# The normaliser look-up of a graph layer's message pass: a table of 64 rows by 98 columns instead of 128 by 49

### Which function is being tuned?

```python
z = leaky_relu(proj_s[src] + proj_t[dst])
e = z @ W_attn.T
m = segment_max(e, src);  e_exp = exp(e - m[src])
denom = segment_sum(e_exp, src)          # one number for each of 6250 source nodes
alpha = e_exp / denom[src]               # looked up again for each edge
msg = feature[src] * alpha[:, None]
agg = segment_sum(msg, dst)              # then @ W_fc.T + b_fc
```

### Which lines change?

The table is split by the low 6 bits: 64 rows by 98 columns, the reciprocal of 1/denom's sums at once, and it lies twice over each other, in partitions 0 to 63 and 64 to 127. Two edge tiles are looked up from the two row halves of TensorE, their results go to two PSUM banks. The bytes are broadcast as two rows of half the length to 64 partitions each, so one-hots are half as wide. The store of the bytes in the first stage is cut into twice as many DMAs; the score pass adds 64's share of the low bits to the upper part (`wide_places`). The wait of `look` on `s_lk3` is for one half later.

```diff
+    LOW = P // 2
+    SIDES = P // LOW
+    WIDE = SIDES * NT
+    BYTES = SIDES * HALF // 4
...
-                    by_place = lo_rows[0, b * P * P:(b * P + n) * P].rearrange("(k j g c) -> j k g c", j=HALF // GROUPS_W, g=GROUPS_W, c=P)
+                    by_side = lo_rows[0, b * P * P:(b * P + n) * P].rearrange("(k s j g c) -> j s k g c", s=SIDES, j=HALF // GROUPS_W, g=GROUPS_W // SIDES, c=P)
                     for j in range(HALF // GROUPS_W):
-                        sp.dma_start(by_place[j, :, :, :], lo_f[j:n:HALF // GROUPS_W, b, :]).then_inc(s_edges, 16)
+                        for s in range(SIDES):
+                            sp.dma_start(by_side[j, s, :, :, :], lo_f[s * HALF // GROUPS_W + j:n:SIDES * HALF // GROUPS_W, b, :]).then_inc(s_edges, 16)
...
+        def low_columns(k):
+            return (looked_up(k) + SIDES - 1) // SIDES * P
+        def low_bytes(k):
+            by_side = lo_rows[0, k * HALF * P:(k + 1) * HALF * P].rearrange("(s c) -> s c", s=SIDES)[:, 0:low_columns(k)]
+            return by_side.unsqueeze(1).to_broadcast([SIDES, LOW, low_columns(k)])
+        tab_wide = count_i[:, 0:WIDE].bitcast(F32)
...
+                    for side in range(SIDES):
+                        for part in range(SIDES):
+                            pe.matmul(psum[side * LOW:(side + 1) * LOW, 0, P + part * HIS:P + (part + 1) * HIS], turned_sum[:, part * LOW:(part + 1) * LOW], join,
+                                      start=True, stop=True, tile_position=(0, side * LOW))
...
+                    def wide_places(first, last):
+                        wait(v, s_hot, 3 * (last // HALF))
+                        low, high = attr[:, 2, first:last], attr[:, 1, first:last]
+                        dve.then(v.tensor_scalar(low, low, LOW - 0.5, float(NT), ALU.is_gt, ALU.mult))
+                        dve.done(v.tensor_tensor(high, high, low, ALU.add))
...
+                    parts = psum[:, 0, P:P + SIDES * HIS].rearrange("p (s n) -> p s n", s=SIDES)[:, :, 0:NT]
+                    dve.done(v.tensor_scalar(tab_wide.rearrange("p (s n) -> p s n", s=SIDES), parts, 1.0 / BIG, None, ALU.max))
                     dve.then(v.tensor_copy(tab_sum[:, :], psum[:, 0, 0:NT]))
+                    dve.done(v.reciprocal(tab_wide, tab_wide))
...
+        def look_psum(u):
+            return psum[:, LOOK_BANK[u % SIDES], u // SIDES * WIDE:(u // SIDES + 1) * WIDE]
...
                     def lows(k):
                         if k < HALVES:
                             wait(sp, s_loT, k - R3 + 1)
-                            n = looked_up(k) * P
-                            sp.dma_start(lo_row[k % R3][:, 0:n], lo_rows[0, k * HALF * P:k * HALF * P + n].partition_broadcast(P)).then_inc(s_lor[k % R3], 16)
+                            sp.dma_start(lo_row[k % R3][:, 0:low_columns(k)], low_bytes(k)).then_inc(s_lor[k % R3], 16)
...
                     def look(k):
                         h = k % 2
                         wait(pe, s_loT, k + 1)
-                        wait(pe, s_lk3, k - 1)
+                        wait(pe, s_lk3, k)
                         for u in range(looked_up(k)):
-                            mm = pe.matmul(psum[:, LOOK_BANK[h], u * NT:(u + 1) * NT], lo_hotT[h][:, u * P:(u + 1) * P], tab_sum[:, :],
-                                           start=True, stop=True)
+                            side, i = slice(u % SIDES * LOW, (u % SIDES + 1) * LOW), u // SIDES
+                            mm = pe.matmul(look_psum(u), lo_hotT[h][side, i * P:(i + 1) * P], tab_wide[side, :], start=True, stop=True,
+                                           tile_position=(u % SIDES * LOW, 0))
                         mm.then_inc(s_look, 1)
...
                     def lows(k):
                         h = k % 2
-                        n = looked_up(k) * P
+                        n = low_columns(k)
                         wait(v, s_lor[k % R3], 16 * (k // R3 + 1))
                         wait(v, s_look, k - 1)
-                        v.tensor_scalar(lo_hotT[h][:, 0:n], lo_row[k % R3][:, 0:n], row_id[:, :], None, ALU.is_equal).then_inc(s_loT, 1)
+                        v.tensor_scalar(lo_hotT[h][:, 0:n], lo_row[k % R3][:, 0:n], row_low, None, ALU.is_equal).then_inc(s_loT, 1)
...
-                            dve.done(v.scalar_tensor_tensor(out=sel[:, u, :], in0=count[:, 0:NT], scalar=attr[:, 1, HALF * k + u:HALF * k + u + 1],
-                                                            in1=psum[:, LOOK_BANK[h], u * NT:(u + 1) * NT], op0=ALU.is_equal, op1=ALU.mult,
+                            dve.done(v.scalar_tensor_tensor(out=sel[:, u, :], in0=count[:, 0:WIDE], scalar=attr[:, 1, HALF * k + u:HALF * k + u + 1],
+                                                            in1=look_psum(u), op0=ALU.is_equal, op1=ALU.mult,
                                                             accum_out=rsum_e[h][:, u:u + 1]))
```

More of the change, by code:

```diff
@@ L426, in _ @@
                 sp.wait_ge(s_zt, 16 * 6)
-                sp.wait_ge(s_edges, 16 * (8 + 2 * (FULL_B + 1)))
+                sp.wait_ge(s_edges, 16 * (8 + BYTES * (FULL_B + 1)))
                 for r in range(PROJ):
@@ L502, in edge_bytes @@
                         dve.done(v.tensor_copy(raw_f, raw_e))
-                        dve.done(v.tensor_scalar(raw_lo, raw_e[:, 0, :, :], P - 1, None, ALU.bitwise_and))
+                        dve.done(v.tensor_scalar(raw_lo, raw_e[:, 0, :, :], LOW - 1, None, ALU.bitwise_and))
                     elif n == 1:
@@ L516, in edge_block @@
                     if b == 0:
-                        v.wait_ge(s_edges, 16 * (8 + 2 * (FULL_B + 1)))
+                        v.wait_ge(s_edges, 16 * (8 + BYTES * (FULL_B + 1)))
                         dve.done(v.memset(attr[:, 0, ET:EC], PAD_NODE))
@@ L938, in graph_transformer_kernel @@
         row_shift = m.take(1)
-        lo_hotT = [m.take(HALF * P) for _ in range(2)]
-        sel = m.take(HALF, NT)
+        lo_hots_all = m.take(2 * HALF // SIDES * P)
+        lo_hotT = [lo_hots_all[:, h * HALF // SIDES * P:(h + 1) * HALF // SIDES * P] for h in range(2)]
+        sel = m.take(HALF, WIDE)
+        row_low = m.take(1)
         rsum_e = [m.take(HALF) for _ in range(2)]
         wide_alpha = [m.take(HALF) for _ in range(2)]
+        mixed = m.take(DC, D)
+        logits = m.take(G, NE)
+        expos = m.take(G, NE)
+        tmp = m.take(G, NE)
         xs = m.take(XS, D)
         hT = m.take(H_RING, D)
-        mixed = m.take(DC, D)
         bias_all = m.take(D)
@@ L951, in graph_transformer_kernel @@
         scratch_b = m.take(G)
-        logits = m.take(G, NE)
-        expos = m.take(G, NE)
         chosen = m.take(NE, G + 1)
@@ L956, in graph_transformer_kernel @@
         carry = m.take(NE, G + 1)
-        tmp = m.take(G, NE)
         stats = m.take(6)
@@ L979, in graph_transformer_kernel @@
         m = Arena(w3T[:, :, :].rearrange("p c j -> p (c j)"), DC * 3 * D)
-        lo_row = [m.take(HALF * P // 4).bitcast(U8) for _ in range(R3)]
+        lo_row = [m.take(HALF // SIDES * P // 4).bitcast(U8) for _ in range(R3)]
         def looked_up(k):
             return HALF if k < EARLY else keep_of(k)
+        def low_columns(k):
[4 more added lines that the diff above has]
+        tab_wide = count_i[:, 0:WIDE].bitcast(F32)
         s_rows = [sem(f"rows_in{i}") for i in range(PASS)]
@@ L1395, in _ @@
                         if k == HALVES - 3:
+                            wide_places(0, HALF * (k + 1))
                             wait(v, s_kst[(HALVES - 4) % RING], 16 * ((HALVES - 4) // RING + 1))
@@ L1399, in _ @@
                                 dve.done(v.memset(same_head[q * DH:(q + 1) * DH, q * DH:(q + 1) * DH], 1.0 / N))
+                    wide_places(HALF * (HALVES - 2), ET)
                     dve.wait()
@@ L2324, in _ @@
                     dve.done(v.memset(xs[0:32, 0, :], 0.0))
+                    for side in range(SIDES):
+                        rows_s = slice(side * LOW, (side + 1) * LOW)
+                        dve.done(v.tensor_scalar(row_low[rows_s, :], row_id[rows_s, :], -float(side * LOW), None, ALU.add))
                     dve.wait()
@@ L2383, in _ @@
                     route.wait()
-                    chunk_table(v, dve, Arena(lo_hotT[0], HALF * P))
+                    chunk_table(v, dve, Arena(lo_hots_all, 2 * HALF // SIDES * P))
                 with v.Else():
@@ L2802, in graph_transformer_kernel @@
             LAST_PIECE = len(PIECES) - 2
-            ROWS_AT = [*[16 * (len([c for c in range(LAST_PIECE + 1) if c % 2 == i and c != 2]) + (LAST_PIECE % 2 == i)) for i in range(2)], 16 * 4, 16 * 4, 16 * 6, 16 * (8 + 2 * (FULL_B + 1))]
+            ROWS_AT = [*[16 * (len([c for c in range(LAST_PIECE + 1) if c % 2 == i and c != 2]) + (LAST_PIECE % 2 == i)) for i in range(2)], 16 * 4, 16 * 4, 16 * 6, 16 * (8 + BYTES * (FULL_B + 1))]
             def rows_of(c):
```

### What does the profiler show before the change?

One profiled execution on the slowest core, in us unless ns is written; L12 is line 12 of the kernel. 1 busy time (PEld: TensorE's weight loads), 2 busy tenths in 40 slices (PEclk: granted clock), 3 DMA queues, 4 the chain that ended last, 5 costly groups with the idle time before them and its releaser, 6 DMA issues. The chain is left out here.

```text
span 2104.8 us, 44477 instructions
## 1 busy us (share of the span) xinstructions
PE 1825.8 (87%) x11807; PEld 1297.6 (62%) x11807; DVE 1496.7 (71%) x6667; ACT 772.6 (37%) x3715; POOL 1164.9 (55%) x1187
## 2 busy tenths in 40 slices
PE   7896888888888888888788789999999499999996
PEld 3464555555555555555455555666666399999996
DVE  7865888887887787878787667888788533433343
ACT  5564454544443444444444201111121133333332
POOL 0033777777777777777777466666555322223222
PEclk9998998998998888999999779999899699999998
DMA  7876888888898988888888698999988566655650
GB/s 234 258 241 187 253 259 246 260 250 250 274 279 267 279 271 270 272 271 273 271 271 265 142 332 297 319 331 322 319 302 291 196 220 195 207 195 195 203 179 26
DMA packets 294754, 524.88 MB, mean 249 GB/s; under 512 B 57616, under 2 KB 206514, under 8 KB 294364
## 3 DMA queue, kind: packets, MB, share of 16 engines
q1 hardware_dynamic: 220364, 297.73, 43.5%
q0 software_dynamic: 74128, 224.16, 35.0%
HBM read 404.15 MB, written 121.21 MB: 250 GB/s over the span
## 5 line engine op out<-in xcount | busy, mean ns | idle before, releaser
L333 POOL DMA_INDIRECT pool_mem<-node_tab,edges x592 | 582.7, 984 | 339.8 <-issue 173.7
L1805 POOL DMA_INDIRECT main<-node_tab,edges x230 | 230.3, 1001 | 186.5 <-PE psum L1975 110.2
L1135 PE MATMUL psum<-main 32*128 32x258 f32 x1568 | 217.1, 469 | 73.6 <-DVE main L1263 72.9
L1145 PE MATMUL psum<-pool_mem,ident 128*128 128x258 f32 x592 | 196.7, 461 | 36.2 <-DMA pool_mem<-node_tab,edges 36.1
L1039 ACT ACTIVATE main<-score_all,neg_max 128x8 f32<-128x8 f32 x98 | 29.6, 302 | 524.8 <-DVE neg_max L1294 516.2
L333 POOL DMA_INDIRECT main<-node_tab,edges x192 | 186.7, 972 | 58.5 <-issue 56.7
L2839 POOL DMA_INDIRECT out_dram<-pool_mem x56 | 56.9, 1016 | 281.1 <-DVE pool_mem L2936 281.1
L2869 PEld LDWEIGHTS psum<-pool_mem,main 128*128 128x128 f32 x1792 | 210.3, 193 | 3.3 <-issue 0.5
L2869 PE MATMUL psum<-pool_mem,main 128*128 128x128 f32 x1792 | 210.6, 276 | 0.1
L1168 PE MATMUL psum<-wkvT,main 128*128 128x512 f32 x392 | 199.8, 635 | 11.1 <-ACT main L1049 10.8
L1045 ACT ACTIVATE main<-main 128x64 f32<-128x64 f32 x784 | 197.9, 334 | 23.8 <-DVE main L1308 23.5
(11 more groups left out here) (285 smaller groups left out, 3484.1 us busy)
## 6 DMA issues: line engine op xcount, KB each, us to landing
main<-in_L_ffn_w_dram SPq DMA_DIRECT2D x64, 1024.0 KB, 5.6
main<-kept_rows SPq DMA_DIRECT2D x64, 768.0 KB, 7.4
kept_rows<-pool_mem SPq DMA_DIRECT2D x48, 768.0 KB, 5.7
main<-kept_rows SPq DMA_DIRECT2D x34, 640.0 KB, 6.9
kept_rows<-pool_mem SPq DMA_DIRECT2D x26, 640.0 KB, 5.2
node_tab<-pool_mem SPq DMA_DIRECT2D x49, 258.0 KB, 3.1
main<-proj_t SPq DMA_DIRECT2D x392, 32.2 KB
kept_rows<-main SPq DMA_DIRECT2D x16, 768.0 KB
```

The costliest lines, as they stand in the source:

```text
L333: g.indirect_dma_start(source_rows(k, u, ZW + D), None, node_tab, bass.IndirectOffsetOnAxis(ap=edges[:, 0, HALF * k + u:HALF * k + u + 1], ...
L1135: mm = pe.matmul(psum[:, Z_BANK[q], 0:ZW], hot_T[h][rows_q, j * P:(j + 1) * P], t_win[rows_q, h, :], start=True, stop=(pair in BY_VECTOR), ...
L1145: pe.matmul(psum[:, Z_BANK[u % GROUPS_W], 0:ZW], ident[:, :], source_rows(k, u, ZW), start=False, stop=True).then_inc(s_z, 1)
L1805: g.indirect_dma_start(rows_g(k)[:, u - keep_of(k), 0:n], None, node_tab, bass.IndirectOffsetOnAxis(ap=edges[:, 0, HALF * k + u:HALF * k + ...
```

### How long did it take before?

| what | value |
|---|---|
| device time, median of 3 | 2101.62 us (2097.41 to 2119.34) |
| the profiled execution's span | 2104.8 us |
| PE busy over the span | 1825.8 us (87%) |
| DVE busy over the span | 1496.7 us (71%) |
| DMA queue q1, share of 16 engines | 43.5% |
| DMA queue q0, share of 16 engines | 35.0% |

### What did the forecast say?

TensorE (114.75 of 124 us) was taken as nearest its limit, with VectorE and DMAs close and a TensorE-VectorE loop. A 20 us gain less 1 to 2 us for stores, table and setup gave 2083 us, range 2062 to 2106.

### Did it help?

Change in run time: +1.6%.

The change makes the kernel slower: 2137.78 us median of 4 runs (2132.93 to 2139.73) against 2099.97 us of the kernel before on the same chip. The ratio is 1.0164, with a 95% interval from 1.0124 to 1.0203, and I had forecast 2083 us. The profiled execution took 2132.93 us, with a span of 2131.0 us. It is the shortest of the four, and the profiled execution before (2104.8 us) is longer than the median there, so the two traces lie 26.2 us apart where the medians lie 37.8 us apart.

A forecast was written before the change was run, and what follows sets the result against it.

The forecast's parts named there:

- TensorE's look-up: Message pass: tiles in two row halves overlap, loads included; 1.7 us a half falls to 0.8 to 1.0 us.
- VectorE, forecast to stay about where it was: Message pass: one-hots fall from 643 ns by about 0.28 us; six picks grow 36 ns each, 0.22 us a half.
- TensorE's later wait on the picked half: Message pass: already implied by the wait on the one-hots, which follow the picks on VectorE; costs nothing.
- The extra stores, the wider table and its setup: Added work of the change outside the gain per half, said to cost 1 to 2 us.
- A gain of 20 us: Message pass: 0.27 us a half, what VectorE and DMAs let through, over some 75 of 98 halves; early ones await gathers.
- The strongest way to slower: TensorE, less busy, gets its lower clock (1.2 GHz) longer, sums stretch, time ends at 2125 us; chance of slower 0.09.
- near their limit, at 0.96: Message pass: DMA engines busy 0.96 of the time, one of three resources near their limits, capping the gain with VectorE.

### Why was the prediction wrong?

The main cause of the measured outcome is the shape of one DMA. The change halves the bytes that are broadcast for the one-hots, but describes the broadcast as 2 by 64 by columns in place of 128 by columns. The packets then run almost one or two at a time where up to 18 had been in flight, the bytes come late, and VectorE waits 61.5 us for them instead of 7.3 us. With the same bytes in the same packets issued as two DMAs of 64 partitions each, and nothing else altered, the changed kernel took 2094.01 us, 0.9958 of the kernel before, where the change as made took 2137.78 us, 1.0164 of it. The quotient of the ratios is 1.0207, so this one dimension costs some 43 us (9 us either way, an estimate from the two intervals). A broadcast with an outermost dimension of 2, put alone into the kernel before, made that kernel 1.0534 times as long.

The trace names no engine for a packet, so that it is two engines is read from the number in flight: never more than 4 with an outermost dimension of 2, in either kernel, and up to 14 and 18 without. It isn't the extra dimension of the pattern as such: stores of the kernel before that have one too, but an outermost dimension of 16, had up to 12 packets in flight. The Trainium skill states the rule (DMA: Bandwidth & Descriptors, "Why a DMA increments its semaphore by 16 and not by 1" and "Rules for kernel authors"): a DMA is spread over the largest number up to 16 that divides the slowest dimension of both of its sides, so an outermost dimension of 2 keeps it on two engines. By that rule the two kernels that lost time use two engines for the bytes and the others 16, and the trace agrees with its few packets in flight.

The bytes are late in two ways, which the traces show apart (means over the halves from the sixth on, the packets taken in order, 128 to a half). A buffer for them is freed when the one-hots of four halves earlier are done. From there to the issue of the broadcast it is 8.7 us, and 5.2 us with two DMAs: the sync queue, which stands in issues for 90% of the pass instead of 53%, comes to it later. From the issue to the last byte it is 8.6 us, and 6.2 us with two DMAs. Together that is 5.8 us more, and with two DMAs the bytes lie ready 5.1 us on the mean before the one-hots start, so the two delays together use up what was to spare and neither does alone. What the pass would take with only one of them was not tested, nor why the queue stands still behind such a DMA.

As an estimate, two engines would have more to do than they can. The 12032 packets of 23 ns are 277 us of engine time, which is 139 us on each of two engines and 17 us on each of 16. The pass from its first to its last one-hot lasts about 460 us, with a mean DMA share of about 0.9, so two engines were asked for 0.30 of the pass by these packets beside some 0.86 by the rest (0.9 less the 17 us), 1.16 in all. The pass grew by less than that, so the share is not a strict measure of what an engine can still take.

Point by point:

- TensorE's look-up, forecast to fall from 1.7 to between 0.8 and 1.0 us a half, by 0.7 us: right in mechanism, slightly high in size. The look-up's busy time went from 157.1 to 97.1 us over 98 halves, or from 1.60 to 0.99 us, 0.61 us a half. The mean of a weight load stayed (205 and 200 ns), and the loads overlap instead: together they keep the engine busy 80.0 us where it was 144.8 us. The Trainium skill (TensorE: Matmul & The Clock Gate, "LDWEIGHTS (loading the stationary operand)") says that a load's time goes by its columns and not by its rows; the two means agree.
- VectorE, forecast to stay about where it was: a small miss. A pick went from 262 to 313 ns, 51 ns and not the 36 that I had drawn from a 256-column instruction of another kind, with no operand in PSUM. A one-hot went from 647 to 448 ns, 199 ns less and not the 280 for which I had named no row. Over the pass that is 566 times 0.051 = 29 us more and 98 times 0.199 = 20 us less, so 9 us of work added.
- TensorE's later wait on the picked half, put at nothing: no run took it back alone, and nothing shows it costing time; VectorE's waits for the look-up fell from 44.4 to 13.5 us.
- The extra stores, the wider table and its setup, put at 1 to 2 us: too small. With the store of the bytes cut into four DMAs a block and nothing else, the kernel before took 1.0029 (1.0005 to 1.0053) of its time. The score pass began at 200.7 us instead of 195.0 us, since VectorE waits 6.3 us instead of 1.0 us for the last of these stores.
- A gain of 20 us, from 0.27 us a half over the later 75 of the 98 halves: the change as made lost 38 us. Once the broadcast is two DMAs, and against a kernel with the old look-up and the same four stores (2110.11 us), the gain is 16 us, 7 us either way. That it comes near 20 us is partly luck, as no row gave the 0.27 us. From the first one-hot of the pass to the 66th the traces of these two kernels take 281.8 and 283.1 us, and from there to the 96th 125.9 and 137.9 us. The kernel before, whose code is the same there as in the one with four stores, takes 287.8 and 140.7 us, so one trace scatters by some 5 us against another. The 12 us of the last third are clear of that; whether the first two thirds gain a little or nothing is open.
- The strongest way to slower, TensorE's lower clock, with 2125 us: not the cause. The clock did fall a little in the pass, from 0.92 to 0.90 of full speed on the mean (from 1.00 to 0.89 between 1371 and 1495 us), though over the whole execution it was 0.914 before and 0.917 after. But with the broadcast as two DMAs the pass ran at 0.91, and at 0.92 in that stretch, and the kernel was 43 us faster; and what the one-hots waited for was bytes.

The step that failed is one not taken. The sum has a term for TensorE, one for VectorE, one for the stores and the table, and none for the broadcast of the bytes. It names the DMA engines as near their limit, at 0.96, and lets them cap the gain, but puts the new shape of this DMA at nothing, without a reason. The runs showed some 43 us in its place, more than twice the forecast gain. The profile before gave the reason to ask, since the one-hots already waited 7.3 us for these bytes, which had 2% of the chain of waits.

### What carries over to other kernels?

When a change rewrites the access pattern of a DMA, read its outermost dimension before its bytes: in 98 halves, 128 packets of 384 bytes in a shape that starts with 2 cost 43 us more than the same packets in two DMAs that start with 64. A group that suddenly waits for a transfer that got smaller, and issues of the same queue that stand still right behind it, are how this looks in a profile. And a gain on the fullest engine counts only after one has looked at what feeds the engine that feeds it.

### What did the runs show of the hardware?

- A broadcast whose outermost dimension is 2 holds its own issuing queue for only 0.51 us, but the issue right behind it for a median of 2.8 us (3.4 us with packets of 768 bytes); behind two DMAs of 64 partitions that median was 0.53 us, and behind one of 128 partitions 0.34 us. This filled the queue to 90% of the pass, from 36%.
- The mean DMA share of the profile hides such an imbalance: in the stretch from 1371 to 1495 us it was 0.92 with the bytes in one DMA that starts with 2, and 0.92 with the same bytes in two DMAs. The rate showed it, 290 against 317 GB/s.
- Two row halves of 64 by 128 take 86 ns of TensorE per instruction (97.1 us for 1132), where one tile over all 128 rows took 139 ns (157.1 us), with twice the moving columns.
